# Graph, LSTM and attention kernel: x transposed loaded in three transfers (2, 6 and 8 batches) instead of five

**Trace summary.** One profiled execution on the slowest core, in us unless ns is written; L12 is line 12 of the kernel. 1 busy time (PEld: TensorE's weight loads), 2 busy tenths in 40 slices (PEclk: granted clock), 3 DMA queues, 4 the chain that ended last, 5 costly groups with the idle time before them and its releaser, 6 DMA issues.

```text
span 120.1 us, 2275 instructions; the slowest of 8 cores (119.0 to 120.1 us)
## 1 busy us (share of the span) xinstructions
PE 108.1 (90%) x703; PEld 95.1 (79%) x703; DVE 96.2 (80%) x329; ACT 81.2 (68%) x184; POOL 30.7 (26%) x56
## 2 busy tenths in 40 slices
PE   6999996999999999999999999999689999997600
PEld 2689974988887888999999999998669989884300
DVE  0355409999899995998998987889979999999840
ACT  4025399679866748758767948656788999895050
POOL 0000497000000000000000000001689757385761
PEclk9999999999999999999999999999999999999855
DMA  3998996000000000000000000000000000103112
GB/s 88 214 230 179 352 342 215 8 0 0 0 3 8 0 0 0 0 0 0 5 0 0 0 0 5 0 0 0 0 5 3 0 0 3 50 2 134 44 44 87
DMA packets 3612, 6.07 MB, mean 51 GB/s; under 512 B 528, under 2 KB 2064, under 8 KB 3472
## 3 DMA queue, kind: packets, MB, share of 16 engines
q1 hardware_dynamic: 3312, 5.77, 17.2%
q10 hardware_dynamic: 288, 0.15, 0.4%
HBM read 4.87 MB, written 1.05 MB: 49 GB/s over the span
## 4 chain that ended last, share of the span: by engine, by line
PE 55%; DVE 21%; DMA 8%; SPq 4%; ACT 4%; issue 3%; POOL 2%; POOLq 0%; DVEq 0%
PE bank L728 54%; DMA x<-wih_t 8%; DVE stats L396 3%; DVE h1T L716 3%; DVE h1T L695 2%; DVE exp_bias L705 2%; SPq L419 2%; DVE x L683 2%; DVE y L720 2%; SPq L425 2%; ACT gate L561 2%; DVE moments L399 1%; DVE whh_lo L665 1%; POOL rstd L482 1%; DVE x_sb L671 1%
## 5 line engine op out<-in xcount | busy, mean ns | idle before, releaser
L561 ACT ACTIVATE gate<-bank,gate_bias 128x256 f32<-128x256 f32 (+2 forms) x78 | 39.7, 565 | 14.7 <-PE bank L728 14.3
L482 POOL TENSOR_TENSOR rstd<-rstd,neg_half 128x2 f32<-128x2 f32 x16 | 11.3, 710 | 70.9 <-DVE rstd L404 70.9
L728 PE MATMUL bank<-state_hi,wih_hi 128*128 128x256 f32 (+2 forms) x78 | 26.0, 336 | 0.8 <-ACT state_hi L524 0.8
L728 PE MATMUL bank<-state_hi,wih_lo 128*128 128x256 f32 (+2 forms) x78 | 25.5, 330 | 0.0
L728 PE MATMUL bank<-state_lo,wih_hi 128*128 128x256 f32 (+2 forms) x78 | 23.9, 335 | 0.3 <-DVE state_lo L631 0.3
L728 PEld LDWEIGHTS bank<-state_hi,wih_hi 128*128 128x128 f32 x78 | 14.7, 188 | 2.6 <-issue 1.4
L728 PE MATMUL bank<-hidden_hi,whh_hi 128*128 128x256 f32 (+2 forms) x48 | 15.1, 324 | 0.9 <-DVE hidden_hi L659 0.9
L728 PEld LDWEIGHTS bank<-state_lo,wih_hi 128*128 128x128 f32 x78 | 14.1, 189 | 1.9 <-DVE state_lo L631 0.8
L728 PEld LDWEIGHTS bank<-state_hi,wih_lo 128*128 128x128 f32 x78 | 14.7, 188 | 0.9
L728 PE MATMUL bank<-hidden_hi,whh_lo 128*128 128x256 f32 (+2 forms) x48 | 14.5, 312 | 0.0
L728 PE MATMUL bank<-hidden_lo,whh_hi 128*128 128x256 f32 (+2 forms) x48 | 12.8, 318 | 0.0
(11 more groups left out here) (92 smaller groups left out, 225.3 us busy)
## 6 DMA issues: line engine op xcount, KB each, us to landing
x<-wih_t SPq DMA_DIRECT2D x4, 256.0 KB, 8.9
x_sb<-x SPq DMA_DIRECT2D x1, 1024.0 KB, 10.6
out<-y SPq DMA_DIRECT2D x8, 128.0 KB, 1.8
weight_xT_sb<-weight_x_t SPq DMA_DIRECT2D x3, 256.0 KB, 6.8
attnT<-whh_t SPq DMA_DIRECT2D x3, 256.0 KB, 9.1
third_sb<-third SPq DMA_DIRECT2D x1, 576.0 KB, 8.2
weight_xT_sb<-weight_x_t SPq DMA_DIRECT2D x1, 192.0 KB, 3.2
first_sb<-first ACTq DMA_DIRECT2D x1, 128.0 KB, 3.5
```

The lines of the kernel that those rows point to most:

```text
L482: ins = tt(columns_of, columns_of, neg_half[:, 0:b - a], ALU.pow)
L561: act.activation(gate_tile(n, gate), gate_psum(n, gate), ACT.Tanh, bias=gate_bias[:, w:w + 1], scale=(1.0 if gate == GG else 0.5) * (1.0 i ...
L728: return nc.tensor.matmul(dst, lhsT, rhs, start=start, stop=stop)
```

**Timings so far.**

| | before |
|---|---|
| median of 3 runs | 121.28 us (121.21 to 121.87) |
| time of the profiled execution | 121.85 us |
| its span, slowest core | 120.1 us (cores 119.0 to 120.1) |
| TensorE matmul busy | 108.1 us, 90% |
| VectorE busy | 96.2 us, 80% |
| ScalarE busy | 81.2 us, 68% |
| chain that ended last: TensorE | 55% of the span |
| chain that ended last: DMA (wih_t transfers) | 8% |
| first transfer of transposed x (192 KB), issue to landing | 3.2 us |
| second (128 KB) | 3.3 us |
| the other three (256 KB each), median | 6.8 us |

**Task.**

```python
# L0, for each batch; adj is 128x128, x[b] is 128x128, all float32
h = relu(adj @ (x @ Wg0 + bg0))
h = relu(adj @ (h @ Wg1 + bg1))
for p in 1, 2, 3, 4:                      # an LSTM with weights of its own over windows of p rows
    last = lstm_last(Wih[p-1], Whh[p-1], bih[p-1], bhh[p-1], windows(h, p))
    h[:, p-1::p] = last                   # written back to the window's last row
x = layernorm(x + h)
# L1: masked attention over the 128 nodes with adj as both masks, then the mix of children and parent
x = layernorm(x + L1(x, adj))
```

**Change tried.** The five transfers become three: batches 0 and 1 (with Wg0), batches 2 to 7, and batches 8 to 15. The transfer of `second` (Wg1 and its bias) was the fourth of the issues and is now the third. XW of a group now waits for the transfer that holds its batches. The bytes, the products and all the orders of work stay.

```diff
-X_PARTS = GRAPH
+X_PARTS = [(0, 2), (2, 8), (8, 16)]
...
-            for i in range(3):
-                load_xT(i)
+            load_xT(0)
+            load_xT(1)
             sp.dma_start(second_sb[:], second).then_inc(second_loaded, 16)
-            for i in range(3, len(X_PARTS)):
-                load_xT(i)
+            load_xT(2)
             load_weights(ih_loaded, raw_ih, wih_t, 1, 1)
...
-                    for i, part in enumerate(X_PARTS):
-                        if GRAPH[n][0] <= part[0] < GRAPH[n][1]:
-                            pe.wait_ge(xT_loaded[i], 16)
-                            ins = per_batch(dst[:, (part[0] - GRAPH[n][0]) * 128:], part, xT_sb, lambda b: wg0)
-                    return ins
+                    part = next(i for i, (a, b) in enumerate(X_PARTS) if a <= GRAPH[n][0] and GRAPH[n][1] <= b)
+                    pe.wait_ge(xT_loaded[part], 16)
+                    return per_batch(dst, GRAPH[n], xT_sb, lambda b: wg0)
```

**Forecast.** TensorE was taken to bound the kernel from about 20 us; 1.2 us lost, 1.18 absorbed and 0 to 0.5 us of earlier weights unusable gave net about +0.1 us: 121.4 us, range 120.6 to 122.4 us.

**Outcome.** Slower: a run takes 2.5% more time than it did.

The changed kernel takes 124.63 us (median of 6 executions, 124.05 to 124.96) against 121.29 us before. The ratio is 1.0252, 95% interval 1.0222 to 1.0282: slower by 3 us.

A forecast was written before the change was run, and what follows sets the result against it.

The forecast's parts named there:

- The weights were to be asked for 0.9 us earlier: SyncE's queue: two fewer issues ask for the weights 0.9 us earlier, landing 0 to 0.9 us earlier, unusable by late TensorE.
- The merged transfer was to land at 5.6 to 6.3 us: Front: the transfer with batches 2 to 7, issued 0.5 us earlier than the old third, lands at 5.6 to 6.3 us.
- TensorE was to lose 0.9 to 1.5 us at the front: Front: XW:1, otherwise starting at 4.75 us, waits for batches 2 to 7, so TensorE loses 0.9 to 1.5 us.
- TensorE's idle time near 19 us: At 18.76 and 19.80 us: TensorE's waits of 0.84 and 0.34 us absorb up to 1.18 us of its lateness.
- TensorE bounds the kernel: From about 20 us on: TensorE sets the time, so the front counts only by when TensorE starts running without a wait.

**Why the prediction was wrong.**

The main cause of the 3 us: XW:1, the second product of TensorE's list (x @ Wg0 for batches 2 and 3), now waits for a 384 KB transfer with batches 2 to 7. On four of the eight cores it landed only at 7.7 to 8.0 us. TensorE idled 2.0 to 2.8 us before XW:1 there, and its matmuls behind the gap ran at half pace for several microseconds more (on core 0 eight 128x128 matmul records in 1.92 us instead of 1.06). Merging only batches 2 to 7 gave the whole loss (ratio 1.0258), with `second` still asked for third as in the changed kernel, a move that no run tests by itself; merging only the last two of the five transfers gave 1.0006. Filling the gap with matmuls of zeros, with the transfers unchanged, brought 2.52% down to 1.12%. So the half pace makes about 1.4% (1.7 us) of the loss and the lateness about 1.1% (1.4 us). The split is rough: the filler itself held up some cores, and with it XW:1 ran at full pace, which on core 0 it did not before the change.

Point by point (XW:3 and HW:3 are the products of batches 8 to 11 with Wg0 and with Wg1):

- The weights were to be asked for 0.9 us earlier, and that was to be worth nothing: right. It was 0.93 us, and the weight transfers were in the chain of core 0 neither before nor after. Merging only the last two transfers, which saves one issue, changed nothing.
- The merged transfer was to land at 5.6 to 6.3 us: a first step that failed. It did on four cores, but on the four that set the time it landed at 7.7 to 8.0. The estimate came from one core's landing times in the kernel before. There, the third transfer, the last with batches 2 to 7, had landed at 5.8 us on core 0, but at 7.2 and 7.3 us on cores 1 and 2 (issue near 1.6 us plus 5.6 and 5.7); it was not waited for that early, so its spread cost little. With the five transfers of before and XW:1 waiting for the third the kernel took 123.07 us, so needing these bytes early already costs 1.1% or more with small transfers.
- TensorE was to lose 0.9 to 1.5 us at the front: the term that was mis-sized. XW:1 on core 0 went from about 5.4 to 7.70 us, 2.3 us, and XW:3 started 4.37 us later. The second half of this, 2.1 us of work at half pace, had no term in the sum: it took the matmuls behind the wait to last as before, and went from core 5, where the first eight records took 1.05 us already in the kernel before (1.88 us on core 0).
- TensorE's idle time near 19 us was to absorb 1.18 us of the loss: the step that failed beside it. In the kernel before that slack belonged to the profiled core 5, which started XW:3 at 10.31 us, earlier than any other core (10.7 to 11.8 us). Core 3 had 0.32 us of it and the other six none over 0.1 us. So core 0 passed on nearly everything: HW:3 moved from 19.52 to 23.76 us (4.24), the span from 119.2 to 123.2 us (4.0). The time rose by less, 3.3 us, as the slowest core before was core 5 with 120.1 us.
- That TensorE bounds the kernel was right: its delay that no slack takes up reached the end nearly in full (4.0 of 4.37 us on core 0).

The Trainium skill, "DMA: Bandwidth & Descriptors", Rules for kernel authors, advises to coalesce many small transfers and speaks of transfers under 64 KB as mostly overhead. The pieces here were 128 KB and more, and the case differs from the rule: merging the last two pieces of 256 KB gave nothing, and the merge of 128 with 256 KB, which a product early in the work waits for, cost 2.6%. The same section advises to issue early and wait late; the data of batches 4 to 7 is waited for earlier in the work here, and the kernel lost time, which agrees.

**What to carry to other kernels.**

Before two transfers are merged, look for the first consumer of the merged piece: it waits for all of it, and what counts is the latest landing over all cores (here 8.0 us against 6.3 on the early ones), not that of the core whose page is read. The slack of one core is not that of the others, so read the slack on each of them.

An early gap in TensorE's work can be dearer than its length. If a wait there can't be avoided, matmuls on zeros into a free bank can win back the part that the pace costs; here they halved the loss, but leaving batches 2 and 3 in a transfer of their own removed it (ratio 1.0006 with the last two transfers still merged). The product of adj with the first result (AGG1:0) needs only the first transfer of x, but stands behind XW:1 in TensorE's list; whether it would fill the gap if it went first was not tried.

**What the runs showed of the hardware that was not expected.**

- How long TensorE idles early in the kernel does not tell its pace afterwards. With only batches 2 to 7 merged, core 6 idled 0.85 us before XW:1 and then ran eight records of XW:2 (x @ Wg0 of batches 4 to 7) in 1.62 us, while core 0 idled 0.79 us and ran them in 1.06 us. Core 7 of the changed kernel idled 1.99 us, ran XW:1 at full pace (four records in 0.71 us), and only then fell: XW:2 took 1.92 us, and the granted clock read 0.50, the level of 1.2 GHz, from 10.5 to 12 us. And two gaps of 1.5 us and more cost no pace: core 4 with only batches 2 to 7 merged idled 1.50 us, and core 2 with the added wait for the third small transfer 1.77 us, and both ran XW:2 in 1.06 us. On both XW:0 had run at full pace. What decides between these was not tried.
- Late landings fall on one core of each neighbouring pair. In the profiled executions of the three kernels with the 384 KB transfer the late cores were 0, 2, 4, 7 (6.5 to 6.8 us), then 1, 2, 5, 7 (6.1 to 6.6) with only batches 2 to 7 merged, and 0, 2, 4, 7 (5.9 to 6.4) with the gap filled, each time exactly one of 0 and 1, 2 and 3, 4 and 5, 6 and 7; the others took 4.1 to 5.4 us. By the spans the pattern is not strict: in one unprofiled execution of the changed kernel cores 4 and 5 were both long (121.5 and 122.6 us). That the pairs contend for something is argued from this pattern, not shown. The Trainium skill, "HBM Reference", Specifications (TRN2), says that the two cores of a memory domain share its bandwidth; no run here shows which cores share one, nor tells bandwidth from order of service. Why the merged transfer brings out this split, while the small ones show it less, stays open.
- The small transfer of `second` (128 KB), issued behind the 384 KB one in the changed kernel, landed 0.4 to 0.9 us after it on every core: it took 4.3 to 5.2 us on the early cores and 6.6 to 7.1 us on the late ones. In the kernel before, behind smaller transfers, it took 5.2 to 6.1 us. So what makes a core late holds for this transfer too; whether the large one ahead delays it is not shown.
